# Four graph layers on one core: a second buffer for the late blocks of counts, and other places for their transposition and for the swap

### Which function is being tuned?

```python
def _L0_gnn_ref(x, edge_index, W_l, b_l, W_r):
    src, dst = (edge_index[0], edge_index[1])
    summed = jax.ops.segment_sum(x[src], dst, num_segments=n)
    deg = jax.ops.segment_sum(jnp.ones_like(src, dtype=x.dtype), dst, num_segments=n)
    agg = summed / jnp.maximum(deg, 1.0)[:, None]
    out = agg @ W_l.T + b_l + x @ W_r.T
    return jax.nn.relu(out)
...
    h = jnp.maximum(_layernorm(x, axis=-1), 0.0)
    x = x + _L0_gnn_ref(h, edge_index, ...)   # sums by dst
    h = jnp.maximum(_layernorm(x, axis=-1), 0.0)
    x = x + _L1_gnn_ref(h, edge_index, ...)   # two convolutions, both by dst
    h = jnp.maximum(_layernorm(x, axis=-1), 0.0)
    x = x + _L2_gnn_ref(h, edge_index, ...)   # one, by src
    h = jnp.maximum(_layernorm(x, axis=-1), 0.0)
    x = x + _L3_gnn_ref(h, edge_index, ...)   # two, by dst, with self loops
```

### What was edited?

There are three buffers of squared counts: blocks 0 to 4 use the first, blocks 5, 7 and 9 the second and blocks 6 and 8 the third, which lies where `zT` and the table lie at other times. Each buffer has a semaphore of its own. Blocks 0 to 4 are squared two blocks later in the building of the matrix; blocks 5 and 6 at its end, between the last small operations of VectorE; blocks 7 to 9 after tiles 0 to 2 of L0's aggregation. The second half of the next weights is split by VectorE before tile 5 of that aggregation, no longer before tile 4. The swap is cut in two: out ("so") after park 3 of L1B, back in ("si") after park 7.

```diff
@@ -120,7 +120,7 @@
 
     squares, _ = place("squares", [P, 2, D], F32, z_at)
     count_squares = [place(f"count_squares{k}", [P, 2 * NS], U16, where)[0] for k, where in
-                     enumerate((p_lo_at + 8 * D * 4, relued_at))]
+                     enumerate((p_lo_at + 8 * D * 4, relued_at, vec_at + 3 * D * 4))]
     zT, _ = place("zT", [P, 2, KF, P], F32, vec_at + 3 * D * 4)
 
     src_hot, dst_hot, apart = [None, None], [None, None], [None, None]
@@ -249,7 +249,7 @@
         sem("span_ready"), sem("span_used"), sem("u_ready"), sem("uhi_done"), sem("ulo_done"))
     normed, squared = sem("normed"), sem("squared")
     parked, turned_in, weight_in = [[sem(f"{what}{r}") for r in range(2)] for what in ("parked", "turned_in", "weight_in")]
-    counts_squared, counts_parked = sem("counts_squared"), sem("counts_parked")
+    counts_squared, counts_parked = sem("counts_squared"), [sem(f"counts_parked{k}") for k in range(3)]
     hidden_done, u_pads, biased, span_coarse, span_exact = (
         sem("hidden_done"), sem("u_pads"), sem("biased"), sem("span_coarse"), sem("span_exact"))
 
@@ -283,7 +283,7 @@
     FIRST_W = (wstage, w_own)
     assert NT % 2 == 0 and WIN * 2 == P and NS % 2 == 0 and RING % 2 == 0
 
-    BY_COUNTING = 6
+    BY_COUNTING = 5
 
     SQUARED_AT = {L0: [(), (), (0,), (1,), (), (), (2,), (3,), (4,), (5,)], L1A: [(i,) for i in range(NT)],
                   L1B: [(), (), (), (0,), (1,), (2,), (3,), (4,), (5,), ()]}
@@ -293,6 +293,15 @@
         for k in range(2):
             if blocks > k:
                 engine.wait_ge(cT_loaded[k], 64 * ((blocks + 1 - k) // 2))
+
+    def count_buffer(b):
+
+        return 0 if b < BY_COUNTING else 1 + (b - BY_COUNTING) % 2
+
+    def wait_counts_parked(engine, b):
+
+        uses = b + 1 if b < BY_COUNTING else (b - BY_COUNTING) // 2 + 1
+        engine.wait_ge(counts_parked[count_buffer(b)], 16 * uses)
 
     def squares_of(dram, m):
 
@@ -451,13 +460,16 @@
                 return [step for i in range(6, NT) for step in turns(s, i - 2) + parks(s, i)] + turns(s, 8, 9)
 
             W = None
+            parts = [(WIN * q, NS * (1 - q)) for q in range(2)]
             order += [step for b in range(BY_COUNTING) for step in (("tp", b), ("tr", b))] + loads[:1]
-            order += [("tp", 6)] + loads[1:2] + [("tr", 6), ("tp", 7), ("tr", 7), ("tp", 8)] + parks(L1A, 0)
-            order += [("tr", 8), ("tp", 9)] + parks(L1A, 1) + [("tr", 9)] + turns(L1A, 0, 1) + [("v", rows[2])]
+            order += [("tp", 5), ("tp", 6), ("tr", 5), ("tr", 6)] + loads[1:2] + [("tp", 7), ("tr", 7), ("tp", 8), ("tr", 8)]
+            order += [("tp", 9)] + parks(L1A, 0) + [("tr", 9)] + parks(L1A, 1) + turns(L1A, 0, 1) + [("v", rows[2])]
             order += loads[2:3] + [("v", rows[5])]
             order += parks(L1A, 2) + turns(L1A, 2) + parks(L1A, 3) + turns(L1A, 3) + parks(L1A, 4, 5) + tail(L1A)
-            order += loads[3:4] + parks(L1B, 0, 1) + turns(L1B, 0, 1) + [("v", rows[6])] + parks(L1B, 2, 3, 4, 5)
-            order += loads[4:5] + turns(L1B, 2) + parks(L1B, 6) + turns(L1B, 3) + parks(L1B, 7, 8, 9) + [("s", None)]
+            order += loads[3:4] + parks(L1B, 0, 1) + turns(L1B, 0, 1) + [("v", rows[6])] + parks(L1B, 2, 3) + [("so", None)]
+            order += parks(L1B, 4, 5)
+            order += loads[4:5] + turns(L1B, 2) + parks(L1B, 6) + turns(L1B, 3) + parks(L1B, 7) + [("si", None)]
+            order += parks(L1B, 8, 9)
             order += turns(L1B, 4) + parks(W, 0) + turns(L1B, 5) + parks(W, 1) + turns(W, 0) + turns(L1B, 6) + parks(W, 2)
             order += turns(W, 1) + turns(L1B, 7) + parks(W, 3) + turns(W, 2) + turns(L1B, 8) + turns(W, 3) + turns(L1B, 9)
             order += loads[5:6] + parks(W, 4, 5) + turns(W, 4) + parks(W, 6) + turns(W, 5) + parks(W, 7) + turns(W, 6)
@@ -468,10 +480,11 @@
                 if kind == "tp":
 
                     sp.wait_ge(counts_squared, what + 1)
-                    sp.dma_start(count_rows[what], count_squares[what >= BY_COUNTING][:, :]).then_inc(counts_parked, 16)
+                    sp.dma_start(count_rows[what], count_squares[count_buffer(what)][:, :]
+                                 ).then_inc(counts_parked[count_buffer(what)], 16)
                 elif kind == "tr":
 
-                    sp.wait_ge(counts_parked, 16 * (what + 2))
+                    wait_counts_parked(sp, what)
                     if what > 1:
                         sp.wait_ge(cT_loaded[what % 2], 64 * (what // 2))
                     for m in range(4):
@@ -502,13 +515,13 @@
                         sp.dma_start(to.rearrange("p k (g i) -> p k g i", i=32),
                                      squares_of(rows_dram[n - 1], m)).then_inc(
                                          (turned_in if s is not None else weight_in)[r], 16)
-                elif kind == "s":
+                elif kind == "so":
 
                     sp.wait_ge(counts_squared, NT)
-                    sp.wait_ge(counts_parked, 16 * (NT + 1))
-                    parts = [(WIN * q, NS * (1 - q)) for q in range(2)]
                     for k, (a, f) in enumerate(parts):
                         sp.dma_start(swap[k], count16[a:a + WIN, :, f:f + NS]).then_inc(swap_out, 16)
+                elif kind == "si":
+
                     sp.wait_ge(swap_out, 32)
                     for k, (a, f) in enumerate(parts):
                         sp.dma_start(count16[a:a + WIN, :, f:f + NS], swap[1 - k]).then_inc(swapped, 16)
@@ -738,7 +751,6 @@
             for s_ in first_rows:
                 act.sem_inc(s_, RING)
             act.sem_inc(deg_out_done, 1)
-            act.sem_inc(counts_parked, 16)
 
             def split_weights(s, slot):
 
@@ -1238,12 +1250,12 @@
 
             def square_counts(b):
 
-                k = int(b >= BY_COUNTING)
-                if k:
-                    dve.wait_ge(counts_out, NW + 2)
-                else:
-                    dve.wait_ge(counts_out, 2 * b + 4)
-                dve.wait_ge(counts_parked, 16 * (b + 1))
+                k = count_buffer(b)
+                dve.wait_ge(counts_out, 2 * b + 4 if b < BY_COUNTING else NW + 2)
+                if 0 < b < BY_COUNTING:
+                    wait_counts_parked(dve, b - 1)
+                elif b > BY_COUNTING + 1:
+                    wait_counts_parked(dve, b - 2)
                 nc.vector.transpose(count_squares[k][:, :], count16[:, b, :]
                                     ).then_inc(counts_squared, 1)
 
@@ -1326,8 +1338,8 @@
                 statistics_2(0, b + 1)
                 statistics_3(0, b + 1)
                 lo(L0, b, r)
-                if b - 2 < BY_COUNTING:
-                    square_counts(b - 2)
+                if b > 3:
+                    square_counts(b - 4)
                 givers(b + 1, 0, found)
 
             for b in range(2, NT - 2):
@@ -1346,7 +1358,7 @@
             dve.wait_ge(deg_done, 4)
             nc.vector.tensor_tensor(deg_in[:, :], deg_parts[:, 0, :], deg_parts[:, 1, :], ALU.add).then_inc(deg_done, 1)
             dve.wait_ge(deg_done, 5)
-            dve.wait_ge(counts_parked, 16 * (BY_COUNTING + 1))
+            wait_counts_parked(dve, BY_COUNTING - 1)
             p_rest(L0, NT - 2, 0)
             nc.vector.tensor_scalar(dis[:, :], deg_in[:, :], 1.0, None, ALU.add).then_inc(scale_step, 1)
             nc.vector.tensor_reduce(top[:, :], deg_in[:, :], AX_X, ALU.max).then_inc(top_done, 1)
@@ -1358,11 +1370,13 @@
             first_own(NT - 2)
             dve.wait_ge(scale_step, 2)
             nc.vector.tensor_tensor(dis2[:, :], dis[:, :], dis[:, :], ALU.mult).then_inc(scale_step, 1)
+            square_counts(BY_COUNTING)
             dve.wait_ge(top_turned, 1)
             nc.vector.tensor_reduce(top1[:, :], ps[0:1, AGG, 0:P], AX_X, ALU.max).then_inc(top_done, 1)
             dve.wait_ge(top_done, 2)
             nc.vector.tensor_scalar(big_i[:, :], top1[:, :], EXACT, None, ALU.is_gt).then_inc(big_ready, 1)
             p_rest(L0, NT - 1, 1)
+            square_counts(BY_COUNTING + 1)
             first_own(NT - 1)
             dve.wait_ge(scale_step, 3)
             dve.wait_ge(inv_step, 2)
@@ -1562,11 +1576,11 @@
                     late = 2 * (s + 1 == L2)
                     split_weights(s + 1, 0)
                     for i in range(NT):
-                        if i == 4 + late:
+                        if i == (5 if s == L0 else 4 + late):
                             split_weights(s + 1, 1)
                         combine(i, i % 2)
-                        if s == L0 and i < NT - BY_COUNTING:
-                            square_counts(BY_COUNTING + i)
+                        if s == L0 and i + 2 < NT - BY_COUNTING:
+                            square_counts(BY_COUNTING + 2 + i)
                         if s == L1B and i in (1, 2):
                             square_weight(KF + 2 * i - 2)
                             square_weight(KF + 2 * i - 1)
```

### Where does the old version spend its time?

One profiled execution on the slowest core, in us unless ns is written; L12 is line 12 of the kernel. 1 busy time (PEld: TensorE's weight loads), 2 busy tenths in 40 slices (PEclk: granted clock), 3 DMA queues, 4 the chain that ended last, 5 costly groups with the idle time before them and its releaser, 6 DMA issues.

```text
span 655.0 us, 11118 instructions
## 1 busy us (share of the span) xinstructions
PE 631.1 (96%) x3047; PEld 511.4 (78%) x3048; DVE 399.9 (61%) x875; ACT 303.4 (46%) x628; POOL 85.4 (13%) x135
## 2 busy tenths in 40 slices
PE   6989999999789999999899999999999999999997
PEld 4547667778668888888688888888888998899886
DVE  6998999967767534453343788754999830441222
ACT  4977776645333445431124241224578753555210
POOL 3442443200000000000000000000354070000000
PEclk9999999999989999999999999999999999999999
DMA  6300325422775520545863266342200000000102
GB/s 222 105 1 2 55 45 80 62 66 75 121 121 155 120 52 7 170 135 134 176 126 48 98 145 174 70 82 57 80 1 1 1 2 1 2 0 1 48 17 95
DMA packets 151843, 48.39 MB, mean 74 GB/s; under 512 B 133500, under 2 KB 137396, under 8 KB 151800
## 3 DMA queue, kind: packets, MB, share of 16 engines
q1 hardware_dynamic: 150520, 45.34, 30.0%
q10 hardware_dynamic: 1280, 2.56, 1.1%
HBM read 30.44 MB, written 17.44 MB: 73 GB/s over the span
## 4 chain that ended last, share of the span: by engine, by line
PE 82%; DMA 5%; DVE 4%; SPq 4%; issue 2%; ACT 1%; DVEq 1%; POOL 0%; ACTq 0%; POOLq 0%
PE ps L1707 30%; PE ps L1800 22%; PE ps L1837 13%; PE ps L1863 8%; PE ps L1686 8%; SPq L478 2%; DMA count_rows<-count_squares 2%; DMA swap<-count 1%; DMA zT<-rows 1%; DVE src_hot L1200 1%; SPq L502 1%; DMA wstage<-in_L_gnn_W_l 1%; PE ps L1700 1%; DVE stats L1172 1%; POOL dst_hot L594 0%
## 5 line engine op out<-in xcount | busy, mean ns | idle before, releaser
L1800 PE MATMUL ps<-p_hi,cstage 128*128 128x512 f32 x400 | 157.2, 393 | 5.6 <-DVE own L1422 4.7
L1800 PE MATMUL ps<-p_lo,cstage 128*128 128x512 f32 x400 | 156.4, 391 | 0.0
L1707 PE MATMUL ps<-w_hi,hT_hi 128*128 128x512 f32 x320 | 126.4, 395 | 2.8 <-DVE hT_lo L1224 2.2
L1707 PE MATMUL ps<-w_hi,hT_lo 128*128 128x512 f32 x320 | 124.7, 390 | 0.0
L1707 PE MATMUL ps<-w_lo,hT_hi 128*128 128x512 f32 x320 | 124.6, 389 | 0.0
L1800 PEld LDWEIGHTS ps<-p_hi,cstage 128*128 128x128 f32 x400 | 75.6, 189 | 23.4 <-DVE own L1422 5.8
L1800 PEld LDWEIGHTS ps<-p_lo,cstage 128*128 128x128 f32 x400 | 75.7, 189 | 15.6
L1686 PE MATMUL ps<-src_hot,dst_hot 128*128 128x320 bf16 x420 | 67.4, 306 | 5.8 <-DVE src_hot L1200 2.7
L1707 PEld LDWEIGHTS ps<-w_hi,hT_hi 128*128 128x128 f32 x320 | 60.1, 188 | 16.2 <-issue 3.6
L1200 DVE TENSOR_SCALAR src_hot<-iota,nodeT 128x640 bf16<-128x640 f16 x210 | 68.3, 381 | 6.1 <-PE ps L1686 4.0
L1707 PEld LDWEIGHTS ps<-w_hi,hT_lo 128*128 128x128 f32 x320 | 60.1, 188 | 12.6
(11 more groups left out here) (156 smaller groups left out, 965.5 us busy)
## 6 DMA issues: line engine op xcount, KB each, us to landing
rows<-squares SPq DMA_DIRECT2D x38, 256.0 KB, 2.5
zT<-rows SPq DMA_DIRECT2D x120, 64.0 KB, 2.5
count_rows<-count_squares SPq DMA_DIRECT2D x10, 320.0 KB, 2.2
countT<-count_rows SPq DMA_DIRECT2D x40, 80.0 KB, 3.2
x<-in_x ACTq DMA_DIRECT2D x1, 2304.0 KB
out_x<-x SPq DMA_DIRECT2D x9, 256.0 KB
wstage<-rows SPq DMA_DIRECT2D x32, 64.0 KB, 2.5
wstage<-in_L_gnn_W SPq DMA_DIRECT2D x2, 1024.0 KB, 5.5
```

What stands on the lines that cost most here:

```text
L1707: last = nc.tensor.matmul(ps[:, bank, :], a[:, r, k, :], w[:, slot, k, :], start=n == 0, stop=n == len(pairs) - 1)
L1800: last = nc.tensor.matmul(ps[:, AGG + r, :], cstage[:, part, k, :], p_[:, k, :], start=n == 1, stop=n == 2 * len(parts) * NT)
```

### What were the times without the change?

| | |
|---|---|
| median of 3 runs | 657.49 us |
| profiled execution, its own time | 656.83 us |
| its span | 655.0 us |
| TensorE matmul busy | 631.1 us (96%) |
| VectorE busy | 399.9 us (61%) |
| ScalarE busy | 303.4 us (46%) |
| chain that ended last: TensorE | 82% |
| chain: DMA, and the sync engine's queue | 5% and 4% |
| chain: VectorE | 4% |

### What was expected?

The prediction took TensorE as the bound nearly everywhere, with gains only where it falls behind its own pace: 657.5 - 8 (L0's aggregation) - 2.5 (L1B's dense products) = 647.0 us, range 644.3 to 651.0.

### What happened to the run time?

New time over old: 0.9845, so faster.

The changed kernel takes 646.92 us, the median of 4 runs (646.21 to 647.54), beside 657.89 us for the kernel before: a ratio of 0.9845, with a 95% interval of 0.9811 to 0.9879. The profiled execution took 647.0 us with a span of 645.1 us. It is faster, by about as much as was forecast, but not all of it where the forecast put it.

What follows compares the result with a forecast made beforehand.

Steps and rivals of the forecast that it cites:

- the largest term: L0's aggregation: 7.5 to 8.3 us expected back, entered in the sum as 8 us.
- The first loss: L0's aggregation takes 53.64 us against L1A's 45.35, 8.3 us lost, as VectorE's buffer wait and piled-up work stop TensorE 4.07 us.
- Every tile of counts arrives before TensorE wants it: L0's aggregation: counted from VectorE's and the sync queue's steps, with margins of only about 1 us at tiles 6 to 8.
- The transpositions moved to the end of the building cost nothing: End of building: VectorE's 1.92 us idle before the maximum holds block 5's 1.5 us; block 6 fits before the last addition.
- The second loss: L1B's dense products: 57.0 us against L1A's 54.40; the swap ahead of turn 4 makes TensorE wait; moved earlier, 2.6 us return.
- The way to no gain: L0's aggregation: flag 1.5 us late and packed reads of blocks 5 to 9 stall TensorE; 658 us; 0.04 for within 0.5%.

### Why the forecast met the time, and where its reasons failed

The forecast was 647.0 us and the kernel takes 646.92. The gain is real and its two largest places were named, but one term was too large by 3 us, one gain of about 2 us wasn't in the sum, and the reason given for the largest term was wrong: that the sum met the time to 0.1 us is luck. The experiments are read against a control, the changed kernel with only a register operation more per visit of a window, which they all carry; it took 649.46 us.

L0 is the first convolution, L1A and L1B are the next two. The sync queue works strictly in turn; for each block of counts it does a round: a store to DRAM, the wait for its landing, and four reads. Behind the last round it fetches the turned features, which the next convolution takes.

- **The main cause: one late block of counts fewer goes through the sync queue after the aggregation of L0 has begun.** Before, the queue worked on four blocks there (6 to 9, 6.4 to 7.4 us a round), and L1A's first turned features came behind them, 41.9 us after the aggregation's start. After, block 6 is stored just ahead of the aggregation, the three rounds of blocks 7 to 9 stay in it, the features come 36.9 us after the start, and the aggregation takes 48.59 us for 53.64. That is 5.05 of the 9.9 us between the two profiled spans. The places bring it and not the buffer: the buffer alone, added to the old kernel together with the control's register operation, made that one 0.5% slower (660.58 us for 656.44, its aggregation 55.42 us), and the new places without the second late buffer took 649.16 us (aggregation 49.39 us), where the control took 649.46. The places of the blocks, the order of the queue that goes with them and the later split of the weights on VectorE were only tried together. The 5.05 us are also those of two single executions: the control and the kernel with the swap put back, whose aggregation is that of the changed kernel, took 50.16 and 49.88 us, as TensorE ran at half clock for a while behind its stop.

- **"The first loss begins with VectorE: transposing block 8 waits 2.39 us for the single buffer": this step failed.** The wait existed and TensorE did stand for 4.07 us behind VectorE. But that stop lay in the shadow of the queue: with the waits for the buffer gone and all places as before, TensorE's stop on VectorE shrank from 4.07 to 1.55 us, and its next stop, on ScalarE, grew from 0.78 to 5.21 us. The chain of waits of the kernel before had said so, as it went from block 6's transposition through four stores to the turned features, with no other piece of VectorE's between them.

- **"Every tile of counts arrives before TensorE wants it ... I expect 7.5 to 8.3 us back": mis-sized, 5.05 us came.** The counts did arrive; the features of the next convolution did not, and ScalarE waits for them ahead of a cast that TensorE needs. TensorE stopped there for 2.48 us. The four late stores of the kernel before had landed in 2.32 to 3.35 us, but block 7's now took 5.33 us, so that a round of 7.38 us fewer brought only 5.05. The trace shows what was under way beside it: the eight reads of blocks 5 and 6 held the queue for 7.25 us, so the 1 MB load of the next weights went out at 154.44 us, 2.6 us ahead of that store, where before it had gone out behind block 6's store. In the changed kernel and in five variants of it with the same order of the queue there, the store landed about 0.8 us after this load did. That points to the load as the reason, but with the load in another place it wasn't tried. With ScalarE's and VectorE's work on those features put one tile later, the aggregation took 45.62 us and the kernel 3.4 us less than the control: this was all but 0.3 us of the missing part.

- **"The transpositions moved to the end of the building cost nothing": right, and the gain of their leaving was overlooked.** Block 5 fitted into VectorE's idle time, which shrank from 1.92 to 0.50 us. Block 6 fitted into the 1.55 us ahead of the last addition, which the rows given for it did not show: it ended at 146.69 us and the addition began at 146.82. What the sum lacked is that the early places had cost something: the two 1.5 us transpositions at 65 and 79 us had each delayed TensorE by about 1 us. With blocks 0 to 4 squared two blocks earlier again and nothing else undone, the stretch from the first product to the aggregation grew from 100.0 to 102.14 us. In the two kernels compared it is 99.72 for 101.49 us. That term of about 1.8 us made good more than half of the term that was too large. How much of it reaches the end is not settled: that kernel took 649.56 us, its control 649.46, as its aggregation of L0 happened to be 2.2 us shorter (47.98 for 50.16 us), 1.4 of them by the clock.

- **"The second loss is the swap: 8.88 us out and as long in, ahead of turn 4 in the queue ... 2.6 us come back": right in place and size.** Turn 4, which fetches features for L1B, went out 5.9 us sooner after the start of the products (6.97 for 12.84 us), where about 6 were forecast. Of the way in only the issue of 1.3 us stood ahead of it; the transfer ran beside turn 4, whose last read took 6.30 us to land. The products of L1B went from 57.01 to 54.40 us. With the swap alone put back they took 57.86 us, the wait of TensorE for the split of the turned features was there again with 2.42 us, and the time was 2.2 us above the control's.

- **The way to no gain, "the two late transpositions delay the flag that opens the aggregation by 1.5 us", and reads packed in the queue make TensorE wait for counts:** the late flag did not come, as VectorE set it 2.75 us ahead of the start of L0's aggregation (144.37 for 147.12), and before 2.50 us ahead of it (146.45 for 148.95). The reads of blocks 5 and 6 were packed, but no wait of TensorE for counts followed; its one wait of 2.48 us was for the features.

### What carries over to other kernels?

When an engine stands still behind another, follow the chain of waits to the next stop too before pricing the first: here a stop in the shadow of a queue that served a later point only moved when it was removed (4.07 to 1.55 us, 0.78 to 5.21 us). In a strictly ordered queue count the rounds that stand ahead of the piece that is needed, with their landings, and look in each engine's own order for a wait on something not yet needed that stands ahead of something that is. A sum that meets the time may hold errors that cancel, so check a forecast stage by stage.

### What did the hardware show beyond that?

After a stop of TensorE of about 2.5 us the matmuls behind it may run at full clock or at half of it, and this is worth over a microsecond. The changed kernel stopped for 2.48 us, had a granted clock of 1.00 behind it and took 9.56 us for 40 matmuls; the kernel with the swap put back stopped for 2.41 us, had 0.56 and 0.59 in the 4 us behind it, and took 10.92 us, while behind its other stop, of 2.42 us in the products of L1B, the granted clock was 1.00; the control stopped for 2.68 us, had 0.54 and 0.60 in the 4 us behind it, and took 10.93 us. After 4.07 us (before) and 5.21 us (the buffer alone) the granted clock was 0.50 for about 3 us or more, and after 1.79 and 1.94 us no matmul was slow for long. At the low level one matmul follows the other after 0.43 us (188.02, 188.45 and 188.87 us in the control), at the high one after 0.227 us (200 in 45.33 us). The Trainium skill, "TensorE: Matmul & The Clock Gate", section "Wait — 56ns, not 53.3ns?", gives 426.7 and 215.7 ns for 512 columns at its two levels, 1.2 and 2.4 GHz; the trace agrees with the first, and is 5% above the second for these 4-byte operands.

One more register operation at each visit of a window came with a time 2.5 us above the changed kernel's, where 1.1 us at most were expected, but how much of it the operations cost is not settled. Of the 3.2 us between the two profiled spans, 1.40 lie ahead of the first product, where kernels with the same operation differ by 2.1 us among themselves, 0.28 in the rest of the building, and 1.57 in the aggregation of L0, 1.37 of these by the clock. The two were not timed beside each other either (the kernel before had 656.44 us beside the one and 657.89 beside the other).
